# Projections with their stages up to 16 tiles apart, and the first layer's next rows quantized in two halves

## What was changed

Mixing: the next group's rows are rounded in two calls of two tiles each, the semaphore counts two, and a transpose waits for its own half. In VectorE's list the halves stand after `add_f(i, 2)` and after `add_f(i, 3)`; the single call stood between the two halves of `gate_f(i, 3)`. Projections: lags and orders of the lists change on all engines, there is one step more, and the order of two stores is exchanged.

```diff
-                    pe.wait_ge(S["xq_ready"].sem, S["xq_ready"].now(i, 1))
+                    pe.wait_ge(S["xq_ready"].sem, S["xq_ready"].now(i, n // 2 + 1))
...
-            def round_x(i):
-                dve.wait_ge(S["xn_ready"].sem, S["xn_ready"].now(i, GROUP))
-                rows = xn[:, :, :].rearrange("p t c -> p (t c)")
+            def round_x(i, half):
+                t0, blocks = 2 * half, 2 * C // BLOCK
+                dve.wait_ge(S["xn_ready"].sem, S["xn_ready"].now(i, t0 + 2))
+                rows, at = xn[:, t0:t0 + 2, :].rearrange("p t c -> p (t c)"), slice(half * blocks, (half + 1) * blocks)
...
-            round_x(0)
+            round_x(0, 0)
+            round_x(0, 1)
...
                 gate_f(i, 3, (0,))
-                if more:
-                    round_x(ahead)
                 gate_f(i, 3, (1,))
                 round_h(i, 3)
                 add_f(i, 2)
+                if more:
+                    round_x(ahead, 0)
                 gate_g(i, 4); gate_g(i, 5)
                 add_f(i, 3)
                 if more:
+                    round_x(ahead, 1)
                     q_elu(ahead, 0); q_elu(ahead, 1)
...
-    LAST_LAG = 16
+    LAST_LAG = 17
...
+                store_x(g)
                 store_parts(g)
-                store_x(g)
...
-                for f, lag in ((project, 5), (turn_parts, 13), (turn_hidden, 11), (light, 12), (turn, 4)):      # TensorE
+                for f, lag in ((turn_parts, 15), (light, 14), (turn_hidden, 12), (turn, 4), (project, 6)):
...
-                if step % G == G - 1 and 0 <= (step - 11) // G < NG:                                            # ScalarE
-                    root((step - 11) // G)
-                    gelu((step - 11) // G)
-                for f, lag in ((square, 6), (keep_v, 6), (high, 12), (copy_hidden, 11), (copy_parts, 13), (copy_turn, 4)):
+                if step % G == 0 and 0 <= (step - 12) // G < NG:
+                    root((step - 12) // G)
+                    gelu((step - 12) // G)
+                for f, lag in ((copy_turn, 5), (square, 8), (copy_parts, 16), (copy_hidden, 13), (keep_v, 7), (high, 13)):
...
-                for f, lag in ((lowest, 13), (weigh, 11), (bias, 10)):                                          # GpSimd
+                for f, lag in ((weigh, 13), (bias, 10), (lowest, 14)):
...
-                if step % G == G - 1 and 0 <= (step - 11) // G < NG:                                            # VectorE
-                    invert((step - 11) // G)
-                for f, lag in ((bias, 6), (hidden, 6), (rest, 12), (norm, 11), (mean_square, 7), (stats, 0)):
+                for f, lag in ((bias, 7), (hidden, 7), (rest, 14), (mean_square, 8), (stats, 0)):
...
-                for f, lag in ((normalise, 4), (add_light, 13), (score, 5)):
+                for f, lag in ((normalise, 4), (score, 5), (add_light, 14)):
...
+                if step % G == 0 and 0 <= (step - 12) // G < NG:
+                    invert((step - 12) // G)
+                if 0 <= step - 12 < NT:
+                    norm(step - 12)
```

More of the change, by code:

```diff
@@ L553, in phase_mix @@
         names = dict(pair_ready=PAIRS, pair_free0=PAIRS // 2, pair_free1=PAIRS // 2, out_ready=OUTS, out_free0=OUTS // 2, out_free1=OUTS // 2,
-                     turned=TURNS, turn_copied=TURNS, xn_ready=GROUP, xq_ready=1, qp_ready=CC, f_gated=8,
+                     turned=TURNS, turn_copied=TURNS, xn_ready=GROUP, xq_ready=2, qp_ready=CC, f_gated=8,
                      var_ready0=1, var_ready1=1, rstd_ready0=1, rstd_ready1=1, z_ready0=GROUP, z_ready1=GROUP, x1b_ready=GROUP, hT_ready=6, hq_ready=GROUP,
@@ L798, in norm_x @@
                                       ALU.subtract, ALU.mult).then_inc(S["xn_ready"].sem, 1)
-            def round_x(i):
-                dve.wait_ge(S["xn_ready"].sem, S["xn_ready"].now(i, GROUP))
-                rows = xn[:, :, :].rearrange("p t c -> p (t c)")
+            def round_x(i, half):
+                t0, blocks = 2 * half, 2 * C // BLOCK
+                dve.wait_ge(S["xn_ready"].sem, S["xn_ready"].now(i, t0 + 2))
+                rows, at = xn[:, t0:t0 + 2, :].rearrange("p t c -> p (t c)"), slice(half * blocks, (half + 1) * blocks)
                 def before_out():
-                    dve.wait_ge(S["turned"].sem, S["turned"].before(i, TURN_USE["XQ", GROUP - 1] + 1))
-                fp4_scales(o, dve, rows, P, GROUP * C // BLOCK, xamax, xscale, xinv)
-                fp4_grid(o, dve, rows, xq[:, :, :].rearrange("p t c -> p (t c)"), P, GROUP * C // BLOCK, xscale, xinv, qy, qm, before_out).then_inc(S["xq_ready"].sem, 1)
+                    dve.wait_ge(S["turned"].sem, S["turned"].before(i, TURN_USE["XQ", t0 + 1] + 1))
+                fp4_scales(o, dve, rows, P, blocks, xamax[:, at], xscale[:, at], xinv[:, at])
+                fp4_grid(o, dve, rows, xq[:, t0:t0 + 2, :].rearrange("p t c -> p (t c)"), P, blocks, xscale[:, at], xinv[:, at], qy, qm, before_out).then_inc(S["xq_ready"].sem, 1)
             def q_elu(i, m):
```

## The program it belongs to

```python
x = L0_attn_x; xn = _layernorm(x)
x = x + _L0_attn_ref(xn, ...) + _L0_ffn_ref(xn, ...)
xn = _layernorm(x)
x = x + _L1_attn_ref(xn, ...) + _L1_ffn_ref(xn, ...)

def fp4_linear(x, w):                 # in _L0_ffn_ref; blocks of 16 values share a scale
    return einsum('bsk,nk->bsn', fp4_quant_dequant(x), fp4_quant_dequant(w))
gate, y = fp4_linear(x, w_gate), fp4_linear(x, w_up)
out = fp4_linear(silu(gate) * y, w_down)

qkv = einsum('bnc,cd->bnd', x, W_qkv) + b_qkv     # in _L1_attn_ref
q, k = _rmsnorm(q, qn_w), _rmsnorm(k, kn_w)       # 16 heads of 16; then softmax attention and W_proj

light_out = feedforward(x, gamma_l, w1_l, b1_l, w2_l, b2_l)   # in _L1_ffn_ref, on all rows
s = einsum('bnd,d->bn', x, routing_token)                     # scores for the routed rows
```

## Baseline

| | |
|---|---|
| Median of 3 runs | 2285.38 us |
| The profiled execution's own time | 2286.34 us |
| Its span in the profile | 2284.6 us |
| Granted TensorE clock, mean of the span | 0.959 |
| Busy: TensorE, ScalarE, VectorE, GpSimd | 89%, 61%, 42%, 14% |
| Mixing stage, one turn of the loop (352 to 436 us): TensorE, VectorE busy | 77.84 and 61.40 of 84 us |
| Projections, 960 to 1080 us: TensorE, VectorE, ScalarE, GpSimd busy | 85.31, 82.61, 65.02, 46.13 of 120 us |
| Projections, 890 to 960, 960 to 1080, 1080 to 1165 us: granted clock | 0.87, 0.94, 0.76 |
| One tile's hidden values rounded on VectorE (first and last operation) | 463.25 to 469.96 us |

### Profiler output for the unedited kernel

One profiled execution on the slowest core, in us unless ns is written; L12 is line 12 of the kernel. 1 busy time (PEld: TensorE's weight loads), 2 busy tenths in 40 slices (PEclk: granted clock), 3 DMA queues, 4 the chain that ended last, 5 costly groups with the idle time before them and its releaser, 6 DMA issues. The chain is left out here.

```text
span 2284.6 us, 32023 instructions
## 1 busy us (share of the span) xinstructions
PE 2030.1 (89%) x10143; PEld 866.2 (38%) x10143; DVE 960.4 (42%) x2275; ACT 1399.7 (61%) x1965; POOL 320.2 (14%) x358
## 2 busy tenths in 40 slices
PE   2896998898898896767669999999999999999998
PEld 1454565565565563334322222222222222222237
DVE  8566686786776774766511333123000000000002
ACT  2332332332322321455559999999999999999972
POOL 5110131231231231333410000000100000000000
PEclk9897999999999998999869999999999999999999
DMA  6200000000000000022231100110111001110004
GB/s 191 65 0 1 1 0 0 0 0 0 0 0 0 0 0 7 28 91 86 93 102 29 29 19 25 29 29 20 43 29 28 28 14 28 28 28 23 19 1 157
DMA packets 59205, 72.50 MB, mean 32 GB/s; under 512 B 12814, under 2 KB 50616, under 8 KB 59128
## 3 DMA queue, kind: packets, MB, share of 16 engines
q1 hardware_dynamic: 52728, 67.55, 9.7%
q10 hardware_dynamic: 5824, 2.38, 0.4%
q0 software_dynamic: 576, 1.57, 0.2%
HBM read 45.38 MB, written 26.08 MB: 31 GB/s over the span
## 5 line engine op out<-in xcount | busy, mean ns | idle before, releaser
L1539 ACT ACTIVATE s_e<-s_sc 128x1024 f32<-128x1024 f32 (+1 forms) x1056 | 980.4, 1002 | 53.6 <-PE s_sc L1570 46.0
L1570 PE MATMUL s_sc<-s_q,s_k 99*128 99x512 bf16 x2048 | 536.7, 383 | 21.0 <-DMA s_q<-softmax_shift 19.1
L1582 PE MATMUL s_ob<-s_e,s_v 128*32 128x512 f32 x4096 | 547.2, 606 | 0.1
L1570 PEld LDWEIGHTS s_sc<-s_q,s_k 99*128 99x128 bf16 x2048 | 158.5, 98 | 529.8 <-ACT s_e L1539 392.6
L1694 DVE COPY s_o<-s_ob 128x512 f32<-128x512 f32 x32 | 22.1, 692 | 671.9 <-PE s_ob L1582 671.9
L1582 PEld LDWEIGHTS s_ob<-s_e,s_v 128*32 128x32 f32 x4096 | 80.6, 108 | 218.3 <-ACT s_e L1539 130.3
L730 ACT ACTIVATE m_th<-m_mm,t_bg 128x512 f32<-128x512 f32 (+1 forms) x48 | 33.0, 687 | 143.9 <-PE m_mm L654 143.9
L720 ACT ACTIVATE m_tf<-m_mm 128x352 f32<-128x352 f32 x64 | 29.7, 464 | 129.3 <-PE m_mm L621 129.2
L645 PE MATMUL m_out<-t_wdq,m_hqT 128*128 128x256 f32 (+1 forms) x384 | 97.2, 396 | 1.1 <-ACT m_hqT L677 1.1
L660 PE MATMUL m_out<-t_wd,m_hT 128*128 128x256 f32 (+1 forms) x384 | 94.5, 388 | 0.0
L621 PE MATMUL m_mm<-t_wgq,m_xqT 128*128 128x352 f32 x256 | 90.6, 477 | 3.9 <-DVEq L845 3.9
(11 more groups left out here) (312 smaller groups left out, 2568.1 us busy)
## 6 DMA issues: line engine op xcount, KB each, us to landing
qk_parts<-p_partsT SPq DMA_DIRECT2D x48, 256.0 KB, 3.0
s_q<-qk_parts SPq DMA_DIRECT2D x192, 64.0 KB
s_k<-qk_parts SPq DMA_DIRECT2D x192, 64.0 KB
t_x<-in_L_attn_x SPq DMA_DIRECT2D x8, 512.0 KB, 3.8
xn_rows<-p_xn SPq DMA_DIRECT2D x8, 512.0 KB, 3.0
x_rows<-t_x SPq DMA_DIRECT2D x8, 512.0 KB, 4.3
t_v<-x_rows SPq DMA_DIRECT2D x8, 512.0 KB, 7.4
out<-t_v SPq DMA_DIRECT2D x16, 256.0 KB, 2.3
```

The costliest lines, as they stand in the source:

```text
L1539: act.activation(ex_of(s)[:, 0:n], sc[s % BANKS_][:, 0:n], ACT.Exp, scale=D ** -0.5).then_inc(S["exp_done"].sem, 1)
L1570: last = pe.matmul(sc[s % BANKS_][:, j * 512:(j + 1) * 512], ks[h][:, kt * P:(kt + 1) * P], qs[h][:, qc * 512:(qc + 1) * 512], start=True, ...
L1582: last = pe.matmul(ob[h][32 * qc:32 * qc + 32, :], vh[h][:, kt, :], ex_of(s)[:, j * 512:(j + 1) * 512], start=kt == 0, stop=kt == KT - 1)
```

## A guess before measuring

Mixing was taken as bound by nearly always busy TensorE, the changed projections by a loop through VectorE and TensorE. 2285 us less 34 us (mixing) and 6 us (projections) gave 2245 us, range 2226 to 2270 us.

## Timing with the edit

Change in run time: -3.4%.

The changed kernel takes 2206.64 us (2205.40 to 2208.54, 4 runs) beside 2285.73 us (4 runs) for the kernel before: a ratio of 0.9655 with a 95% interval of 0.9638 to 0.9671, 79 us off.

| Stretch | Before, us | After, us | Difference, us |
|---|---|---|---|
| First hidden tile's transposes in mixing (start) | 213.1 | 208.3 | -4.8 |
| From these to the last hidden tile's transposes | 654.0 | 615.8 | -38.2 |
| From these to the first transposes of the projections | 35.4 | 35.4 | 0 |
| Projections, to the first score matmul of the attention | 272.9 | 237.5 | -35.4 |
| The rest | 1109.2 | 1106.9 | -2.3 |

The account below looks back on a forecast made before the run.

Parts of the forecast that it names:

- the sum for the projections: Projections stage: 21 us saved over 23 tiles in the full pipeline, 14 us lost while filling, net gain about 6 us.
- TensorE's one large wait: First layer's mixing: the 4.47 us wait for the fourth rounded hidden tile goes in each of 7 turns, 31 us.
- the halves would be in time: Mixing: the half roundings fall into VectorE's waits; the first, about 5 us, is ready before its transposes are due.
- the earlier first turn: Mixing: the first turn starts earlier, some 3 us more gained.
- The loop: Changed projections: projection, VectorE's reading, normalised rows, transpose, next projection take 6.4 us a step; 26.8 us for four tiles.
- VectorE's part: Projections: VectorE's share of the 6.4 us step, about 2.7 us, from 2.93 us, less 0.7 us, plus 0.34 us.
- the 0.2 us of handoffs: Projections: handoffs between engines, added to the 6.4 us step.
- The 1.2 us in every fourth step: Projections: an extra 1.2 us on top of the 6.4 us step in every fourth step.
- The filling: Projections while the pipeline fills: 5.3 us instead of 3.95 us for 8 tiles plus two spreads, 14 us lost.
- The strongest way to the other side: Projections: pauses keep TensorE slow, each projection about 2.5 us more, some 75 us, about 2320 us; slower by over 0.2%: 0.08.

## Looking back

### Why the prediction was right in direction and too small

The change took 79 us off; I had forecast 40 us (2245 us, at least 2226 us). The main cause is that waits left the lists of TensorE in two stages: with the mixing part alone the kernel took 2237.8 us, with the projections' part alone 2248.5 us, beside about 2285 us. The step that failed is the sum for the projections: 21 us saved in the full pipeline less 14 us lost while it fills, where the trace has 38 us and 6 us. In mixing one term was missing.

*Mixing, forecast 34 us, 43 us in the trace: right mechanism, a missing term.* I said that TensorE's one large wait, 4.47 us for the fourth rounded hidden tile, would go in each of 7 turns, and that the halves would be in time. Both hold. With the order changed but the rounding in one piece the kernel took 2268.7 us: TensorE then waited 2.08 us for the rows in each turn. What I left out is that the wait also cost the rate after it. Behind the 4.47 us the granted clock read 0.50 for 3.6 us and 0.84 for the next 3.4 us, so part of it was at the lower level (1.2 GHz), while it read 1.00 in the changed kernel. The transposes and matmuls there took 1.54, 1.96 and 3.48 us before and 0.87, 1.13 and 2.95 us after. That is 2.03 us; 4.47 + 2.03 less the 0.85 us by which another wait grew is the 5.65 us of this turn. Over the seven turns the slow work costs 1.3 to 2.9 us, 1.77 us in the mean, and 7 x (4.47 + 1.77 - 0.85) = 37.7 us is nearly all of the 38.2 us that the loop lost; the other 4.8 us are the earlier first turn, where I had 3 us. I had both durations of the transposes in view and took only the idle time.

The Trainium skill (TensorE: Matmul & The Clock Gate, "HAM oscillation — how this bites in real kernels") describes a loop whose waits let the array fall back to the lower clock each time, so that the matmuls behind the wait pay again. The trace agrees, with slow work behind the 4.47 us in each of the seven turns.

*Projections, forecast 6 us, 35 us in the trace: the sum was wrong in three terms.*

- The loop. I named the loop that binds the changed stage: projection, VectorE's reading of it, the normalised rows, their transpose, next projection. It is there: each transpose waits 1.04 us for the normalised rows. I put it at 6.4 us, and it took 5.76 us. VectorE's part was 2.22 us instead of 2.7 us: the normalisation took 0.42 us where I read 0.79 us in a row of before, and my own terms (2.93 - 0.7 + 0.34 us) come to 2.57 us and not to 2.7 us. The rest is most of the 0.2 us of handoffs that I added. The 1.2 us in every fourth step came out at 1.28 us. Four tiles take 24.3 us instead of my 26.8 us, and the 23 tiles from the ninth on took 139.0 us instead of 176.6 us: 38 us, where I had 21 us.
- The filling. I took 3.95 us for each of the first 8 tiles before. That pace held for five of these steps; the first took 6.3 us and the last two 7.7 and 5.4 us. They took 39.1 us before and 45.2 us after, a loss of 6 us instead of 14 us (and the first of them starts 1.8 us later after the stage's first transposes).
- The end. From the last projection to the first score matmul the stage is 5.6 us shorter, a term that my sum lacked; what in it is faster was not tried.

*Why the projections are faster.* In the kernel before, four tiles took 30.5 us: about 6.1 us in each step and 6.2 us more around the group step, every fourth one, in which ScalarE does the square roots and Gelu of four tiles. The step of 6.1 us was held by two loops of about that length, one through VectorE waiting for ScalarE's bf16 copy of the same step, one through ScalarE's copies of the parts ahead of the copy that the next projection needs. When the bf16 copy alone was moved one step ahead, the step stayed at 6.10 us and the kernel took 0.9968 of its time; what it gained came from behind the group step, where the q, k matmuls took 1.98 us instead of 3.5 to 3.7 us. In the group step ScalarE's root and Gelu, with two table loads of 1.28 us, stood between VectorE, ScalarE and TensorE in one step: 2.54 and 2.43 us of waits on TensorE and then a q, k matmul group of 3.5 us (1.98 us elsewhere), at a granted clock of 0.56. Without the table loads, Gelu replaced by Identity, the kernel took 2270.1 us, 15 us less; two periods of four tiles then took 27.6 us. The change moves all these handoffs a step apart at once; neither part tried alone gives its 35 us (by the traces, 16.5 us of the stage without the table loads and 11.3 us with the copy a step ahead).

*The strongest way to the other side* was that the new pauses keep TensorE at the slow rate, about 2320 us. It did not come: the full projections ran at a granted clock of 1.00 over four tiles (0.95 before), and one group of matmuls of 2.78 us was seen in the full pipeline, where four tiles then took 26.0 us.

Why the normalisation is faster: its time goes with what GpSimd does beside it, in both kernels. In the full pipeline before, a GpSimd operation of 256 columns ran beside its first 0.64 us, and it took 0.79 us (15 of 32 tiles). In the changed kernel the end of another ran beside its first 0.27 us, and it took 0.42 us (13 tiles); in four late tiles that overlap was 0.60 us, and it took 0.75 to 0.76 us. In the kernel before it took 0.40 to 0.41 us too, in the 13 tiles in which no GpSimd operation as wide lay beside it. The score took 0.92 us with 0.64 us of overlap and 0.41 us with none. The Trainium skill (SBUF — State Buffer, "Who interferes with whom") says that such an operation on VectorE and one on GpSimd can lock each other out of a shared port; the durations fit, and no run took GpSimd's work away. So I read as the normalisation's cost what was in part GpSimd's.

### What to carry to other kernels

A wait on the busiest engine should be priced with the slower work behind it: here 4.5 us of waiting cost 5.8 to 7.4 us. Where engines run their lists in steps, follow each loop from a product back to its producer before pricing a new order; two loops of equal length hide each other, and undoing one leaves the step as it was (6.10 us here). A duration read beside other engines' work need not be the duration in the new order: look at several rows of the operation, and at what lies beside them.

### What the runs showed of the hardware that I had not expected

Waits of like length did not always cost the rate. With mixing's rows rounded in one piece, waits of 2.08 to 2.13 us on TensorE were followed by eight matmuls of 5.32 us in four turns and of 3.63 us in three. In the changed kernel waits of 2.33 us in every fourth step of the projections left the next matmul group at 1.88 us in most cases and at 2.78 us once; without the table loads, the same pattern of waits (1.04 and 2.42 us) was followed by groups of 1.98 us twice and then of 3.12, 2.83 and 3.09 us. The same operation on VectorE, the normalisation of one tile, took from 0.40 to 0.80 us within one kernel. Where a GpSimd operation of 256 columns or more ran as it began, it ended about 0.15 us after that one: 0.27 us of overlap went with 0.42 us, 0.60 with 0.76 us, and 0.64 with 0.79 us. Beside GpSimd's power of 8 columns, which runs 1.75 us, normalisation and score kept about 0.41 us.
